# A Swin-style block pair and a non-local block on eight cores: denominators shifted by VectorE, projection one unit behind, operands of all images loaded directly

## What was changed

The denominators are moved by a VectorE `stream_shuffle` into a new tile `dn` and no longer by a matmul; ScalarE reads `dn`. The projection of a unit comes one unit later, not two. The layer norm ahead of the MLP begins in the unit with k = 0 (before, k = 1), and in that unit the queries and keys of the unit after next come last. In the second network all four images' operands are loaded from the split tiles directly, the right sides on SyncE's queue and the left sides on GpSimd's; the way by DRAM is gone, except for the tokens `token_rows` that the residual needs, whose rows are laid out in another order.

```diff
     cols["ident"] = np.eye(P, dtype=f)
-    cols["shift"] = (p[:, None] == (p - x + 16 + x % 16)[None]).astype(f)
...
         nd = sb("nd", [P, 2, 4, WTOK])
+        dn = sb("dn", [P, 4 * WTOK])
         lden = sb("lden", [P, 4 * WTOK])
...
...
-        po, pdn = ps[:, 1, 0:256], ps[:, 1, 256:512]
-        ppr = ps[:, 0, 3 * P:4 * P].rearrange("p (w n) -> p w n", w=2)
+        po = ps[:, 1, 0:256]
+        ppr = ps[:, 1, 2 * P:3 * P].rearrange("p (w n) -> p w n", w=2)
         def masked_kind(u, i):
...
         def att_tensor(pe, ahead, last):
-            done = {"values": 0, "keys": 0, "projected": 0}
+            done = {"values": 0, "keys": 0, "projected": 0, "summed": 0}
             def bank_0_read():
...
                 after(pe, a_vx, done["values"])
-                after(pe, a_res, done["projected"])
             def values(u):
...
                 after(pe, a_nd, u)
-                after(pe, a_ld, u)
+                after(pe, a_res, done["projected"])
                 for i in range(IMGS):
...
                 mm.then_inc(a_pv, 1)
-            def denominators(u):
-                pe.wait_ge(a_nd, u + 1)
-                nc.tensor.matmul(pdn, const("shift"), nd[:, u % 2].rearrange("p i n -> p (i n)"),
-                                 start=True, stop=True).then_inc(a_den, 1)
+                done["summed"] += 1
             def project(u):
                 pe.wait_ge(a_ots, u + 1)
-                after(pe, a_k32, done["keys"])
-                after(pe, a_vx, done["values"])
+                pe.wait_ge(a_nd, done["summed"])
                 after(pe, a_res, u)
...
                 more = blk == 0
-                early = k == 3 and more
-                def second_norm():
-                    pe.wait_ge(a_mxx, u + 1)
-                    pe.wait_ge(a_res, u - 1)
-                    centred_pairs(pe, 2 + 2 * blk, pair, (xa, xb)[blk])
                 def next_unit():
...
                 if k == 1:
-                    exp_scores(u, first=second_norm, third=lambda: variances_pairs(pe, 2 + 2 * blk, pair))
                     pe.wait_ge(s_ln[pair], 2 * blk + 3)
+                    exp_scores(u)
                 elif k == 2:
                     exp_scores(u, third=lambda: contract(pe, blk, pair))
-                elif early:
+                elif k == 3:
                     pe.wait_ge(s_ln[pair], 4)
...
-                if k == 2:
-                    denominators(u - 1)
-                    values(u + 1)
-                    pe.wait_ge(s_mres[pair], blk + 1)
-                max_scores(u + 1, 0)
-                if k == 0:
-                    pe.wait_ge(a_qx, u + 2)
-                    project(u - 2)
-                max_scores(u + 1, 1)
-                if k == 0:
-                    denominators(u - 1)
-                    values(u + 1)
-                    queries_keys(u + 2, True)
-                elif early:
-                    denominators(u - 1)
+                if k == 3:
+                    project(u - 1)
+                    max_scores(u + 1, 0)
+                    max_scores(u + 1, 1)
                     max_scores(u + 1, 2)
-                    pe.wait_ge(a_qx, u + 2)
-                    project(u - 2)
                     sums(u)
...
                     max_scores(u + 1, 3)
-                elif k != 2:
+                elif k == 2:
                     values(u + 1)
-                    if u + 2 < TOTAL:
+                    pe.wait_ge(s_mres[pair], blk + 1)
+                    max_scores(u + 1, 0)
+                    max_scores(u + 1, 1)
+                    project(u - 1)
+                    if more:
+                        pe.wait_ge(a_exp, 4 * u + 4)
+                        centred(pe, 3, pair, xb)
+                    max_scores(u + 1, 2)
+                    max_scores(u + 1, 3)
+                    if more:
+                        variances(pe, 3, pair)
+                    sums(u)
+                else:
+                    max_scores(u + 1, 0)
+                    max_scores(u + 1, 1)
+                    values(u + 1)
+                    if u + 2 < TOTAL and k != 0:
                         queries_keys(u + 2, True)
...
                         pe.wait_ge(s_late, 16)
+                    if u == 0:
+                        pe.wait_ge(s_fold, FOLDED)
                     if u > 0:
-                        denominators(u - 1)
-                if k == 2 and more:
-                    pe.wait_ge(a_exp, 4 * u + 4)
-                    centred(pe, 3, pair, xb)
-                if not early:
+                        project(u - 1)
                     max_scores(u + 1, 2)
                     max_scores(u + 1, 3)
-                    if u == 0:
-                        pe.wait_ge(s_fold, FOLDED)
+                    if k == 0:
+                        pe.wait_ge(a_exp, 4 * u + 4)
+                        pe.wait_ge(a_res, u)
+                        centred(pe, 2 + 2 * blk, pair, (xa, xb)[blk])
                     sums(u)
-                if k == 0:
-                    project(u - 1)
-                elif k == 1:
-                    pe.wait_ge(a_red, 4 * u + 8)
-                    expand(pe, blk, pair)
-                elif u >= 2 and not early:
-                    if k == 2 and more:
-                        variances(pe, 3, pair)
-                    project(u - 2)
-            last(exp_scores, denominators, sums, project)
+                    if k == 0:
+                        variances(pe, 2 + 2 * blk, pair)
+                        queries_keys(u + 2, False)
+                    elif k == 1:
+                        pe.wait_ge(a_red, 4 * u + 8)
+                        expand(pe, blk, pair)
+            last(exp_scores, sums, project)
         def att_scalar(act, ahead):
             def queries(u):
...
             def sums_logs(u):
...
                 after(act, a_rden, u)
-                nc.scalar.activation(lden[:], pdn, ACT.Ln).then_inc(a_ld, 1)
+                nc.scalar.activation(lden[:], dn[:], ACT.Ln).then_inc(a_ld, 1)
             def invert_sums(u):
...
             for u in range(TOTAL):
-                k = turn(u)
+                k = turn(u) if u < TOTAL - 1 else None
                 pair, blk = pair_of(u - 4), block_of(u - 4)
                 more = blk == 0
-                next_early = k == 3 and more
                 n = 2 + 2 * blk
+                def inverse_sums():
+                    if u > 0:
+                        sums_logs(u - 1)
+                        invert_sums(u - 1)
                 if k == 1:
-                    squares_pairs(act, n, pair)
-                if next_early:
+                    reciprocals(act, n, pair)
+                if k != 2:
+                    inverse_sums()
+                if k == 3:
                     queries(u + 1)
...
                 for i in range(IMGS):
-                    if i == 2 and k == 1:
-                        logs_pairs(act, n, pair)
+                    if i == 2 and k == 2:
+                        inverse_sums()
                     exps(u, i)
-                if next_early:
+                if k == 3:
                     values(u + 1, True)
-                if k == 1:
-                    reciprocals(act, n, pair)
-                if u > 0:
-                    sums_logs(u - 1)
-                    if k == 0 or next_early:
-                        invert_sums(u - 1)
-                if u + 2 < TOTAL and k != 2:
+                if k == 2 and more:
+                    squares(act, 3, pair)
+                if u + 2 < TOTAL and k not in (0, 2):
                     queries(u + 2)
                     keys(u + 2)
-                if u > 0 and k != 0 and not next_early:
-                    invert_sums(u - 1)
-                if u + 1 < TOTAL and not next_early:
+                if u + 1 < TOTAL and k != 3:
                     values(u + 1)
+                if k == 0:
+                    squares(act, n, pair)
+                    sums_copy(u)
+                    logs(act, n, pair)
+                    queries(u + 2)
+                    keys(u + 2)
                 if u + 2 < TOTAL and k != 2:
...
                 if k == 2 and more:
-                    squares(act, 3, pair)
+                    deviations(act, 3, pair)
+                if k != 0:
+                    sums_copy(u)
                 if k == 1:
...
                         gelu(act, blk, pair, f)
-                sums_copy(u)
-                if k == 1:
                     table(EXP_AND_LN)
-                if k == 2 and more:
-                    deviations(act, 3, pair)
                 if u == 2:
...
+        SUMS_ROWS = [16 + row % 16 for row in range(32)]
         def att_vector(dve, ahead):
             def first_keys(u):
...
                 after(dve, a_vx, u)
-                after(dve, a_pr, u - 2 if turn(u - 1) == 1 else u - 3)
                 after(dve, a_s, 4 * u - 4)
...
                 op.then_inc(a_qx, 1)
+            def denominators(u):
+                dve.wait_ge(a_nd, u + 1)
```

(131 more changed lines are left out.)

## The program it belongs to

```python
def ref_1(x):                       # x: (32, 32, 32, 32), tokens = 32 x 32 pixels, C = 32
    t = layernorm(tokens(x))
    for shift, mask in ((0, None), (4, mask)):          # two blocks
        h = roll(layernorm(t), -shift)                  # 8 x 8 windows, 8 heads of 4
        q, k, v = split(windows(h) @ qkv_w + qkv_b)
        a = softmax(q * SCALE @ k.T + bias + mask)
        t = t + roll(unwindow((a @ v) @ pw + pb), shift)
        t = t + gelu(layernorm(t) @ f1w + f1b) @ f2w + f2b
    return image(t)

def ref_2(x):                       # the second network: xf is (b, 32, 1024)
    g_x = einsum('bcn,oc->bno', xf, Wg) + bg
    f = softmax(einsum('bnc,bcm->bnm', xf.T, xf))       # 1024 x 1024 scores an image
    return Wz @ (f @ g_x) + bz + x
```

## Baseline

| | |
|---|---|
| time, median of 3 runs | 306.0 us (305.44 to 307.0) |
| time of the profiled execution | 308.0 us |
| its span, slowest of 8 cores | 306.2 us (the cores: 299.5 to 306.2) |
| TensorE busy | 220.4 us (72%) |
| ScalarE busy | 170.5 us (56%) |
| VectorE busy | 159.4 us (52%) |
| GpSimd busy | 113.0 us (37%) |
| weight loads of TensorE | 120.7 us (39%) |
| table loads of ScalarE | 9, 1.283 us each (mean) |
| DMA | 13.30 MB in 8257 packets |

### One profiled run, no edit

The page is one execution under the profiler, slowest core; times in us unless marked ns, Lnnn a source line. Parts: engine busy times, 40 slices in busy tenths (PEclk is TensorE's granted clock), DMA queues, the critical chain, the costliest instruction groups (busy, mean ns, idle before and its releaser), DMA issues.

```text
span 306.2 us, 8100 instructions; the slowest of 8 cores (299.5 to 306.2 us)
## 1 busy us (share of the span) xinstructions
PE 220.4 (72%) x3234; PEld 120.7 (39%) x3234; DVE 159.4 (52%) x300; ACT 170.5 (56%) x417; POOL 113.0 (37%) x157
## 2 busy tenths in 40 slices
PE   2988797899978998879998674004998007479982
PEld 1554464554445553455444440003363004236430
DVE  2178977767466745666586473002568003428412
ACT  1467778669856778666796427002476004328880
POOL 4325757664944729745557300000141001011111
PEclk9959999999997999989999998555899756959997
DMA  6533000000230200001103111111041112200000
GB/s 162 150 81 116 4 2 3 2 2 3 69 73 11 60 5 3 2 2 35 39 3 84 59 51 52 43 70 46 14 115 54 51 56 74 67 16 11 10 19 17
DMA packets 8257, 13.30 MB, mean 43 GB/s; under 512 B 1084, under 2 KB 3292, under 8 KB 8220
## 3 DMA queue, kind: packets, MB, share of 16 engines
q1 hardware_dynamic: 7356, 11.21, 13.0%
q0 software_dynamic: 384, 0.79, 0.9%
q10 hardware_dynamic: 480, 0.79, 0.9%
HBM read 4.90 MB, written 3.15 MB: 26 GB/s over the span
## 4 chain that ended last, share of the span: by engine, by line
PE 34%; DMA 19%; SPq 12%; DVE 6%; ACT 5%; issue 4%; POOL 2%; DVEq 0%; POOLq 0%; ACTq 0%
DMA rop<-cr 7%; DMA split_rows<-lo 6%; DMA token_rows<-xb 6%; PE ps L1278 6%; PE ps L1332 3%; SPq L1529 3%; PE ps L636 3%; SPq L1554 3%; PE ps L441 3%; SPq L1518 3%; PE ps L680 2%; PE ps L666 2%; DVE mneg L951 2%; PE ps L648 2%; PE ps L659 2%
## 5 line engine op out<-in xcount | busy, mean ns | idle before, releaser
L1278 PE MATMUL ps<-rop,lop 127*128 127x512 f32 (+1 forms) x128 | 45.4, 471 | 50.1 <-DMA rop<-cr 26.1
L1396 DVE TENSOR_REDUCE m<-ps 128x1 f32<-128x512 f32 x64 | 41.5, 680 | 69.7 <-PE ps L1278 69.7
L1026 POOL TENSOR_TENSOR kbx<-k,cst 64x1024 fp32r<-64x1024 f32 (+1 forms) x32 | 57.1, 1787 | 39.1 <-ACT k L800 21.2
L1478 ACT ACTIVATE ex<-ps 128x512 f32<-128x512 f32 x64 | 35.5, 603 | 55.9 <-PE ps L1278 55.9
L951 DVE TENSOR_REDUCE mneg<-ps 128x8 f32<-128x512 f32 x64 | 41.9, 686 | 27.8 <-PE ps L636 27.6
L1278 PEld LDWEIGHTS ps<-rop,lop 127*128 127x128 f32 (+1 forms) x128 | 24.6, 212 | 66.2 <-DMA rop<-cr 27.3
L815 ACT ACTIVATE ex<-ps 128x512 f32<-128x512 f32 x64 | 33.6, 600 | 14.1 <-PE ps L666 14.1
L636 PE MATMUL ps<-kbx,qm 128*128 128x512 f32 x64 | 26.8, 470 | 7.1 <-DVE mneg L951 2.7
L1492 POOL TENSOR_TENSOR tmp<-nd,rcp 128x128 f32<-128x128 f32 x7 | 3.2, 458 | 67.0 <-DVE rcp L1412 67.0
L943 DVE SCALAR_TENSOR_TENSOR qx<-ps,folds,cst 128x512 f32<-128x512 f32 x32 | 22.4, 741 | 0.1
L666 PE MATMUL ps<-bst,keyhot 128*128 128x512 f32 x64 | 20.8, 429 | 0.0
(11 more groups left out here) (138 smaller groups left out, 340.7 us busy)
## 6 DMA issues: line engine op xcount, KB each, us to landing
split_rows<-hi SPq DMA_DIRECT2D x6, 256.0 KB
kbx<-byr SPq DMA_DIRECT2D x4, 256.0 KB, 3.6
kbx<-bmq SPq DMA_DIRECT2D x4, 256.0 KB, 3.6
kbx<-bmq SPq DMA_DIRECT2D x8, 128.0 KB, 3.0
lop<-split_rows SPq DMA_DIRECT2D x2, 384.0 KB
rop<-split_rows SPq DMA_DIRECT2D x2, 384.0 KB
xa<-x_dram ACTq DMA_DIRECT2D x4, 128.0 KB, 6.3
byk<-biases_dram SPq DMA_DIRECT2D x4, 128.0 KB, 6.3
```

The source lines that it names most:

```text
L1026: nc.gpsimd.tensor_tensor(pairs(kbx, b, a)[r, ws], k32[r, b, ws].unsqueeze(2).broadcast_to([64, count, NH, WTOK]), head8[r].unsqueeze(1).u ...
L1278: return nc.tensor.matmul(out, lhs[:, i, nb * P:(nb + 1) * P], rhs[:, i, h * HALF:(h + 1) * HALF], start=True, stop=True)
L1396: nc.vector.tensor_reduce(m16[:, i % 2, nb, half:half + 1], max_bank(m), AX_X, ALU.max).then_inc(n_red, 1)
L1478: nc.scalar.activation(e3[:, e % BLOCKS, :], exp_bank(e), ACT.Exp).then_inc(n_exp, 1)
```

## Forecast, written ahead of the run

TensorE was taken to set the attention's pace and DRAM waits to stall it in the second network. From 306 us: minus 44 waits, plus 3 kept, plus 3.5 GELU, minus 3 clock, minus 4 attention gives 261.5 us, range 253 to 272.

## On the chip

New time over old: 0.8437, so faster.

The changed kernel takes 258.31 us (median of 4 runs, 257.91 to 259.08) against 306.31 us before: a ratio of 0.8437, 95% interval 0.8407 to 0.8468, 48.0 us less. The profiled execution's slowest core has a span of 256.6 us.

A forecast was written before the change was run, and what follows sets the result against it.

The forecast's parts named there:

- Megabytes by way of DRAM: In the second network, small rows of maxima queue behind megabytes written to DRAM and read back; TensorE waits 44.0 us.
- Three waits gone, the fourth about 3 us: In the second network, waits of 17.89, 4.26 and 18.20 us vanish; the 3.63 us for part 4 stays about 3.
- The GELU, put at 3.5 us: In the second network, the last half's GELU is exposed: two calls and two table loads, adding 3.5 us.
- The clock, put at 3 us: In the second network, the granted clock, 0.66 behind the long wait, falls less, saving 3 us.
- Four us from the attention: In the attention, sixteen denominator matmuls, 6.9 us, leave TensorE; 4 us is counted as the chain to projection tightens.
- The opposing case: In the attention, the projection waits about 3 us in each of 16 units, 48 us, giving about 309 us; slower 0.03.
- The sum: Over the whole kernel: 306 - 44 + 3 + 3.5 - 3 - 4 = 261.5 us.

The follow-up runs named there:

- the two places tried: Kernel before with direct loads and VectorE's shuffle: at the unit's head, 264.66 us; between the second and third reduction of maxima, 268.19 us.

## Review

### Why the prediction was right about the time and wrong about several steps

The forecast was 261.5 us (253 to 272), and the kernel takes 258.3 us. The time is right, in part by luck: the sum that led to it put the gain behind the attention 8.6 us too small and counted on a gain of 4 us in the attention that did not come, and these errors cancel in part. Its picture of the main cause was only half right. "The attention" is here the stretch up to the MLP of its last half, "behind it" is the rest; means of the 8 cores where no core is named.

**The main cause.** The kernel before sent the rows of the odd images and the tokens through DRAM in transfers that ran at a busy share of 0.12 to 0.13 (writing) and 0.19 (reading), that of 2 and 3 of the 16 DMA engines. TensorE waited for the operands and for the small rows of maxima queued behind them, 46.5 us in five waits on the slowest core. The change removes these transfers or spreads them: with its loads alone the kernel took 260.25 us, a ratio of 0.8439, as the whole change with 0.8437; with everything but the loads it took 311.1 us.

**"Megabytes by way of DRAM" failed as the mechanism.** The prediction named the write to DRAM and the read back as what the rows queue behind. That the queue was the place is right. But with the same bytes, the same two passes and the same order of issues, and only the patterns changed to 128 rows outermost for the writes and 32 for the reads, the kernel before took 258.11 us, ratio 0.8388. The way by DRAM did not cost the 46 us; its patterns did, and loads that go around DRAM were not needed to win them back.

**Three waits gone, the fourth about 3 us: the size was off.** The prediction summed four waits to 44 us and kept 3 us of the last, 3.63 us for a row of maxima, because it stands behind the second half's tokens. It vanished too: in the new layout the write of the tokens lands in 2.2 us. A fifth wait of the kernel before, ahead of image 3's scores, was left out of the sum and went as well. It is 2.52 us on the slowest core and 0.56 to 1.81 us on the others:

```profile
266.00 0.47 PE L1278 MATMUL ps<-rop,lop 127*128 127x512 f32 x1 [2.52 <-issue]
```

**The GELU, put at 3.5 us.** The prediction expected the GELU of the last half, hidden before in the first long wait, to be exposed. It costs TensorE 1.0 us: its two calls (1.27 us) and the table load (1.28 us) run while TensorE still has seven matmuls of scores to do, and only then it waits for the first exponential behind them.

**The clock, put at 3 us,** was mis-sized: it gives back more than twice that. The 431 matmuls behind the attention keep TensorE busy for 64.46 us before and 57.72 us after, 6.7 us less. The granted clock of that stretch is 0.75 to 0.79 on the eight cores before and 0.97 to 0.98 after; in the kernel before it was 0.50 (1.2 GHz) in the first wait and 0.66 in the 9 us behind it. No run changed the clock by itself, but with only the DRAM transfers spread the busy time fell as much, to 57.8 us.

**Four us from the attention: this step failed.** The prediction took 4 us there for the sixteen matmuls that leave TensorE. The attention takes 159.0 us before and after. The matmuls did leave: TensorE's busy time in it fell from 138.5 to 131.1 us. But its idle time rose as much, from 20.5 to 27.9 us. The cause is the place of the queries and keys in the first unit of four: put back behind the values, the whole change takes 254.4 us (ratio 0.8283, 0.8235 to 0.8331) and its attention 155.2 us, 3.8 us less, with 23.4 us of idle time. As the waits have it, issued last they let GpSimd begin the spread of the keys late (on one core it waited 25.1 us for them, 18.2 us with the queries in their usual place), and the projection behind it waited 6.5 us in place of 1.3 us. So the forecast 4 us were there in the rest of the change, and this last part of it spent them. They do not belong to the shuffle alone: with the direct loads and the old order it made the attention 6.2 and 8.2 us longer at the two places tried (165.3 and 167.3 against 159.1 us). Which part of the new order pays for it was not isolated.

**The opposing case** was a wait of 3 us in each of 16 units because the projection comes one unit sooner, 48 us in all. In 110 us of attention these waits came to 5.2 to 6.5 us on the eight cores, none above 1.8 us, and with the keys in their usual place to 1.1 to 1.7 us.

**The sum.** Behind the attention 40.5 us were forecast and 49.1 us came. TensorE's idle time there fell by 42.3 us, where the waits and the GELU had been put at 37.5, and its busy time by 6.7 us, where the clock had been put at 3. The attention gave 4 us less than forecast.

### What to carry to other kernels

When a queue holds up a kernel, read the busy share of the DMA engines before the bytes: here shares of 2/16 and 3/16 belonged to transfers with 2 and 3 outermost blocks, and another pattern for the same bytes gave all that the redesign of the data's way did (258.1 us, against 260.3 us with the direct loads alone). When a matmul is taken off the busiest engine, look for what else in that stage ends last: here the queries and keys of a later unit, issued late to make room for the new chain, spent the whole gain, and only a run without that one move showed it.

### What the runs showed of the hardware that was not expected

- The outermost size of a transfer's pattern decided its speed: writes of 256 KB as 2 x 64 x 512 moved at 51 GB/s together (a busy share of 0.13), and the tokens' 256 KB as 128 x 512 landed in 2.2 us.
- Behind such transfers SyncE's issue itself took long: 4.79 us for the write of the low part, 0.44 us with the spread pattern.
- The shuffle of 128 x 256 values took 0.436 us on VectorE, much like the 0.43 us of the matmul that it replaces, but on an engine whose place in the chain is another: in the old order, among the maxima, ScalarE's logarithm waited 12.4 us for it in all.
